# Routed rows placed in pages of 256 from a counter, the pages cleared during the first stage

## The diff under test

Every net has a counter of pages of 256 rows. When a batch's rows of a leaf don't fit in the leaf's open page, the leaf takes the next pages of the counter, so the rows of a net fill pages 0 to 46 in order and tile i of the second stage is page i. The buffer shrinks from 135,424 rows to 12,288 a net. The bookkeeping is 20 GpSimd and 10 VectorE steps a batch in the first stage (the last batch has 10 GpSimd steps), each a small instruction that waits for the one before; a table of the leaf of every page is made at the end of that stage with three TensorE transposes. All 141 pages are cleared in the first stage by transfers of 256 KB on SyncE's queue, two after each head's loads for the first 32 heads and one after each of the next 77. The table making, the clears and the placing of results are gone from the second stage. In the third, the split of the first batch's values into two parts moves from ahead of step 0 to step 1.

```diff
+        def clears_after(n):
+            fast = 2 * STEPS // QT * 2
+            if n < 0:
+                return []
+            ks = (2 * n, 2 * n + 1) if n < fast else (n + fast,)
+            return [k for k in ks if k < NETS * N_TILES]
...
                 for h in range(GH):
                     if 0 <= u + 1 < 2 * B:
                         load_stack(b, g, h)
+                    for k in clears_after(QT * u + h):
+                        clear(k // NETS, k % NETS, cleared_for(k))
...
+            def clear(i, n, r):
+                wait_alone(sp, s_nz, 6)
+                rows = xs[n][TILE * i:TILE * i + TILE, :].rearrange("(p j) c -> p (j c)", p=P)
+                sp.dma_start(rows, zeros[:]).then_inc(s_clear[r], 16)
...
                     for r, n, t in scatters(b, g, s):
                         pool.wait_ge(s_slot, r + 1)
+                        pool.wait_ge(s_clear[r], 16 * (pages_by(r) - (pages_by(r - 1) if r else 0)))
                         keep.scatter(pool, r, n, t, s_scat[r % 2])
+                    for r, k in paging(b, g, s):
+                        new_pages(r, k)
...
+            def new_pages(r, k):
+                if k == 0:
+                    nc.gpsimd.tensor_tensor(over[:], got[:], room, ALU.subtract).then_inc(s_page, 1)
...
+                if k == 9:
+                    nc.gpsimd.tensor_tensor(more[:], fresh[:], start, ALU.subtract).then_inc(s_page, 1)
...
+                if k == 19:
+                    nc.gpsimd.tensor_tensor(start, cap, base, ALU.add).then_inc(s_page, 1)
...
-            def slots(r, lag):
...
+            def place(r, k):
...
+                if k == 3:
+                    dve.wait_ge(s_page, PAGE * r + PAGE_MORE)
+                    nc.vector.tensor_tensor(row.rearrange("p (t n) l -> p t (n l)", n=NETS),
+                                            beyond.rearrange("p (t k) -> p t k", k=NCOL),
+                                            more[:].unsqueeze(1).to_broadcast([P, QT, NCOL]), ALU.mult).then_inc(s_place, 1)
...
             sp.wait_ge(s_set, SETUP)
             for k in range(TRANSFERS):
                 weight_transfer(sp, 0, k)
-            for n in range(NETS):
-                sp.dma_start(xs[n][SPARE:SPARE + TILE, :].rearrange("(p j) c -> p j c", p=P),
-                             zeros[:]).then_inc(s_spare, 16)
-            sp.wait_ge(s_tab, TAB_ZERO)
-            for q in range(4):
-                for at_row in loaded(mybir.EngineType.SP, zero_at, 4 * q, 4, SPARE - TILE):
-                    clear_end(sp, 0, at_row)
...
                     wait(sp, s_ft, j - X_TILES + 1)
-                    sp.dma_start(xr[:, j % X_TILES], xs[n][bass.ds(in_rows[n][i % GROUP], TILE), :]
+                    sp.dma_start(xr[:, j % X_TILES], xs[n][TILE * i:TILE * i + TILE, :]
...
-                if 40 <= j < 40 + B:
-                    places(j - 40)
...
-            for half in (0, 1):
-                val_part(0, half)
+                if g == 1:
+                    val_part(0, 0)
+                    val_part(0, 1)
```

More of the change, by code:

```diff
@@ L39 @@
 TAB = 48
-STRIDE = B * S + TILE
-SPARE = LEAVES * STRIDE
-IN_ROWS = SPARE + TILE
 OUT_ROWS = N_TILES * TILE
-THRESHOLDS = B * S // TILE
+IN_ROWS = (N_TILES + 1) * TILE
+AHEAD = 9
 TREE = 8
-PICK = 3
-SETUP = 4
+PICK = 2
+PLACE = 10
+PAGE = 20
+PAGE_MORE = 10
+SETUP = 3
 PIECES = 6
@@ L73 @@
 NODES_AT = (42, 58, 74, 90)
-TREE_AT, SCATTER_AT, SCATTER_EVERY = 27, 60, 4
+TREE_AT, PLACE_AT, SCATTER_AT, SCATTER_EVERY = 27, 56, 74, 4
+PLACE_STEPS = [0, 1, 2, 13, 14, 15, 17, 65, 66, 67]
 STACK_INC = 16 * 6
@@ L142, in __init__ @@
         self.neg_half = sb("neg_half", [P, QT])
[L143 to L147, removed]
         self.slot = sb("slot", [P, B, QT * NETS], mybir.dt.int32)
-        self.sel = sb("sel", [P, B, (QT + 1) * NETS, LEAVES], BF16)
+        self.tile_leaf = sb("tile_leaf", [1, NETS, TAB], mybir.dt.int32)
         self.y_at = (nc.sbuf_base + 31) // 32 * 32
@@ L224, in window_attention @@
         row = rest[:, 0:QT * NCOL].rearrange("p (t l) -> p t l", l=LEAVES)
+        sel = sb("sel", [P, (QT + 1) * NETS, LEAVES], BF16)
+        slot_f = sb("slot_f", [P, QT * NETS])
+        slot_more = sb("slot_more", [P, QT * NETS])
+        state = sb("state", [P, 7, NCOL])
+        count, cap, room, base, into, owner = (state[:, i] for i in range(6))
+        start = state[:, 6]
+        got = sb("got", [P, NCOL])
+        over = sb("over", [P, NCOL])
+        sums = sb("page_sums", [P, 3, NETS, AHEAD + LEAVES])
+        pages = sums[:, 0, :, AHEAD:]
+        whole = float(3 << 22)
+        first = sums[:, 2, :, AHEAD - 1:AHEAD - 1 + LEAVES]
+        fresh = sb("fresh", [P, NCOL])
+        more = sb("more", [P, NCOL])
+        step_a = sb("step_a", [P, NCOL])
+        step_b = sb("step_b", [P, NCOL])
+        step_c = sb("step_c", [P, NCOL])
+        leaf_id = sb("leaf_id", [P, NETS, LEAVES])
+        page_no = sb("page_no", [P, 1])
+        page_leaf = sb("page_leaf", [P, NETS])
+        zeros = sb("zeros", [P, 2 * C])
+        beyond = go[:].rearrange("p t k -> p (t k)")
         earlier = sb("earlier", [P, P], BF16)
@@ L282, in window_attention @@
         s_nz = sem("routing_constants")
-        s_tables = sem("counting_tables")
+        s_leaf_id = sem("leaf_numbers")
+        s_clear = [sem(f"pages_cleared_for_batch{r}") for r in range(B)]
+        s_state = sem("state_cleared")
+        s_place = sem("place_step")
+        s_page = sem("page_step")
+        s_owned = sem("page_leaf_ready")
+        s_lt = sem("page_leaf_transposed")
         s_small = sem("nodes_loaded")
@@ L307, in batches @@
             unit(B + 1, 0)
+            unit(B + 1, 1)
         def jobs(b, g, step, lag):
@@ L350, in route_job, with paging, placing @@
             return (r + 1, 1, JOBS[1].index(f"R{i}")) if i < 3 else (r + 2, 0, JOBS[0].index("R3"))
+        def paging(b, g, step):
+            for r in range(B):
+                now = STEPS * (2 * b + g - 2 * (r + 2)) + step - PLACE_AT
+                for k in range(PAGE if r < B - 1 else PAGE_MORE):
+                    if k // 2 == now:
+                        yield r, k
+        def placing(b, g, step):
+            for r in range(B):
+                now = STEPS * (2 * b + g - 2 * (r + 2)) + step - PLACE_AT
+                for k in range(PLACE):
+                    if PLACE_STEPS[k] == now:
+                        yield r, k
         def scatters(b, g, step):
@@ L365, in late, with pages_by, cleared_for @@
                         yield w, w % 2, h
+        def pages_by(r):
+            return NETS * (S * (r + 1) // TILE + LEAVES - 1)
+        def cleared_for(k):
+            return next(r for r in range(B) if k < pages_by(r))
+        def clears_after(n):
[4 more added lines that the diff above has]
+            return [k for k in ks if k < NETS * N_TILES]
         @block.sync
@@ L540, in unit @@
                         nc.gpsimd.tensor_copy(v_sum[1][:], v_sum[0][:, GH:HEADS, :]).then_inc(s_vsum1, 1)
+            def new_pages(r, k):
+                if k == 0:
+                    pool.wait_ge(s_state, 2)
+                    pool.wait_ge(s_jdone, before(ALL_JOBS, r + 2, 0, JOBS[0].index("K0")) + 1)
+                    wait(pool, s_place, PLACE * r)
+                else:
+                    pool.wait_ge(s_page, PAGE * r + k)
+                alone(pool)
+                wide = [t.rearrange("p (n l) -> p n l", l=LEAVES) for t in (over[:], fresh[:], step_a[:])]
+                if k == 0:
+                    nc.gpsimd.tensor_tensor(over[:], got[:], room, ALU.subtract).then_inc(s_page, 1)
+                if k == 1:
+                    nc.gpsimd.tensor_scalar(over[:], over[:], 1.0 / TILE, 0.5 - 0.5 / TILE,
+                                            ALU.mult, ALU.add).then_inc(s_page, 1)
+                if k == 2:
+                    nc.gpsimd.tensor_scalar(over[:], over[:], 0.0, whole, ALU.max, ALU.add).then_inc(s_page, 1)
+                if k == 3:
+                    nc.gpsimd.tensor_scalar(pages, wide[0], -whole, None, ALU.add).then_inc(s_page, 1)
+                if 4 <= k < 8:
+                    by, of, to = 1 << (k - 4), (0, 1, 2, 1)[k - 4], (1, 2, 1, 2)[k - 4]
+                    nc.gpsimd.tensor_tensor(sums[:, to, :, AHEAD - 1:AHEAD - 1 + LEAVES],
+                                            sums[:, of, :, AHEAD - 1:AHEAD - 1 + LEAVES],
+                                            sums[:, of, :, AHEAD - 1 - by:AHEAD - 1 - by + LEAVES],
+                                            ALU.add).then_inc(s_page, 1)
+                if k == 8:
+                    nc.gpsimd.tensor_scalar(wide[1], first, float(TILE), None, ALU.mult).then_inc(s_page, 1)
+                if k == 9:
+                    nc.gpsimd.tensor_tensor(more[:], fresh[:], start, ALU.subtract).then_inc(s_page, 1)
+                if k == 10:
+                    nc.gpsimd.tensor_tensor(sums[:, 0, :, AHEAD - 1], first[:, :, LEAVES - 1], pages[:, :, LEAVES - 1],
```

(139 more changed lines are left out.)

67 lines of the change are left out of this document (7 added, 60 removed).

## The program it belongs to

```python
x = layernorm(x + window_attention(x))     # x: (8, 1024, 256) f32, 16 heads of 16, window -32..31
# then, for each of three nets q, k, v, over all N = 8192 rows of x:
cur = zeros(N)
for _ in range(4):                         # a tree of 15 nodes chooses one of 16 leaves
    score = einsum('nd,nd->n', xf, node_w[cur]) + node_b[cur]
    cur = 2 * cur + 1 + (score >= 0)
leaf = cur - 15
out = relu(xf @ w1[leaf] + b1[leaf]) @ w2[leaf] + b2[leaf]     # 256 -> 64 -> 256
# then softmax(q k^T / 16) v within each batch, added to x, and layernorm again
```

## Baseline

| what | value |
|---|---|
| median of three runs | 2228.48 us |
| profiled execution | 2222.3 us, span 2220.6 us |
| busy: PE, DVE, ACT, POOL | 1949.8, 1609.8, 1349.6, 910.5 us |
| first stage, 320 to 1180 us: PE busy, DVE busy, DMA share, GB/s | 838.73 us, 688.35 us, 0.58, 109 |
| 1340 to 1360 us: PE busy, DMA share, GB/s | 0.00 us, 1.07, 337 |
| second stage, 1400 to 1500 us: PE busy, DVE busy, DMA share, GB/s | 75.97 us, 84.60 us, 0.93, 327 |
| transfers of zeros | 51 of 256 KB |
| bytes moved by DMA over the span | 280.94 MB |

### One profiled run, no edit

The page is one execution under the profiler, slowest core; times in us unless marked ns, Lnnn a source line. Parts: engine busy times, 40 slices in busy tenths (PEclk is TensorE's granted clock), DMA queues, the critical chain, the costliest instruction groups (busy, mean ns, idle before and its releaser), DMA issues. The chain is left out here.

```text
span 2220.6 us, 44618 instructions
## 1 busy us (share of the span) xinstructions
PE 1949.8 (88%) x14349; PEld 1548.5 (70%) x14349; DVE 1609.8 (72%) x4187; ACT 1349.6 (61%) x2511; POOL 910.5 (41%) x1400
## 2 busy tenths in 40 slices
PE   3899999999999999999999841867879489999997
PEld 2567767676677676676766641766768379999997
DVE  2687887977878868878778335797969267777775
ACT  2788887787777777877877302565746144444442
POOL 4432434455555545654554355000020746655611
PEclk8999999999999999999999655999989799999999
DMA  3556544745556475457454129989777323333311
GB/s 66 108 70 116 95 72 100 127 84 121 101 100 133 88 143 97 96 121 122 86 111 96 47 78 302 349 300 293 253 218 233 103 76 96 96 96 96 96 39 41
DMA packets 194337, 280.94 MB, mean 127 GB/s; under 512 B 46989, under 2 KB 107450, under 8 KB 194106
## 3 DMA queue, kind: packets, MB, share of 16 engines
q1 hardware_dynamic: 144362, 172.14, 37.7%
q0 software_dynamic: 29440, 68.98, 10.6%
q10 hardware_dynamic: 20304, 36.97, 4.5%
HBM read 104.16 MB, written 92.27 MB: 88 GB/s over the span
## 5 line engine op out<-in xcount | busy, mean ns | idle before, releaser
L1018 DVE CUSTOM_DVE_ANT_0 above<-p_half,above 128x512 f32<-128x512 f32 x1024 | 684.0, 683 | 203.0 <-ACT above L850 139.4
L850 ACT ACTIVATE above<-p_diff 128x512 f32<-128x512 f32 x1024 | 602.3, 606 | 206.5 <-PE p_diff L740 170.3
L740 PE MATMUL p_diff<-d_stack,q_stack 96*128 96x512 bf16 x1024 | 392.2, 386 | 21.4 <-DMA d_stack<-d_parts 13.8
L744 PE MATMUL p_half<-k_stack,q_stack 96*128 96x512 bf16 x1024 | 386.7, 380 | 11.9 <-DVE row_max L1018 8.9
L1391 POOL DMA_INDIRECT raw<-sorted_y,place x192 | 207.2, 1079 | 392.6 <-DMA sorted_y<-y_tile 337.4
L789 PEld LDWEIGHTS p_pv<-v_win,w_win 128*128 128x128 f32 x2048 | 299.4, 194 | 43.2 <-ACT w_win L875 3.8
L789 PE MATMUL p_pv<-v_win,w_win 128*128 128x34 f32 x2048 | 287.0, 265 | 1.0 <-ACT w_win L875 1.0
L156 POOL DMA_INDIRECT sorted_x<-y,slot x192 | 201.7, 1050 | 86.6 <-issue 49.3
L1647 ACT ACTIVATE pt_hi<-p_one 128x512 fp32r<-128x512 f32 x128 | 69.8, 596 | 269.0 <-PE p_one L1518 230.0
L740 PEld LDWEIGHTS p_diff<-d_stack,q_stack 96*128 96x128 bf16 x1024 | 137.6, 135 | 77.8 <-issue 32.5
L869 ACT ACTIVATE w_win<-p_win 128x512 f32<-128x512 f32 x256 | 154.3, 603 | 44.7 <-PE p_win L765 40.2
(11 more groups left out here) (222 smaller groups left out, 4986.5 us busy)
## 6 DMA issues: line engine op xcount, KB each, us to landing
x_tile<-sorted_x SPq DMA_DIRECT2D x141, 256.0 KB, 4.5
sorted_y<-y_tile ACTq DMA_DIRECT2D x141, 256.0 KB
q_stack<-q_parts SPq DMA_DIRECT2D x256, 96.0 KB
k_stack<-k_parts SPq DMA_DIRECT2D x256, 96.0 KB
sorted_x<-zeros SPq DMA_DIRECT2D x51, 256.0 KB, 4.4
d_stack<-d_parts SPq DMA_DIRECT2D x256, 48.0 KB
v_win<-v_tiles POOLq DMA_DIRECT2D x16, 544.0 KB, 5.1
v_win<-v_tiles POOLq DMA_DIRECT2D x32, 272.0 KB, 5.9
```

The lines of the kernel that those rows point to most:

```text
L740: nc.tensor.matmul(p_diff[s % 2][:], qs, d_stack[0:SPLIT_ROWS, h, :], start=True, stop=True).then_inc(s_diff, 1)
L744: nc.tensor.matmul(p_half[s % 3][:], qs, k_stack[0:SPLIT_ROWS, h, HALO + S // 2:HALO + S], start=True, stop=True).then_inc(s_half, 1)
L850: nc.scalar.activation(above[:, s % 4], p_diff[s % 2][:], ACT.Relu).then_inc(s_above, 1)
L1018: nc.vector.tensor_tensor_reduce(out=above[:, s % 4], in0=p_half[s % 3][:], in1=above[:, s % 4], scale=1.0, scalar=-3.0e38, op0=ALU.add, o ...
```

## On the chip

The edit cost 1.3% of the run time.

The changed kernel takes 2260.32 us (median of ten runs, 2246.41 to 2267.13) against 2229.93 us before (ten runs): a ratio of 1.0131, 95% interval 1.0106 to 1.0156. Slower by 1.3%, or 30 us. The profiled execution took 2257.61 us with a span of 2255.7 us, 35.1 us longer than before; the trace before is of an execution 7.6 us under its kernel's median and the one after of one 2.7 us under, so the traces differ by some 5 us more than the medians.

A forecast was written before the change was run, and what follows sets the result against it. TensorE was taken to bound the first stage, transfers the stage change, VectorE and transfers together the tile loop. Sum: 2228.5 - 6 (stage change) - 16 (tile loop) + 5 (first stage) = 2211 us, range 2192 to 2225 us.

The forecast's parts named there:

- The first stage: First stage: the 141 clears (36 MB) and about 3 us of VectorE work a batch mostly fit into slack; 5 us charged.
- this way to the other side: Clears sharing SyncE's queue hold TensorE 0.3 us at 128 heads: 38 us lost, about 2244 us; slower by over 0.5%: 0.08.
- the placing work: First stage: about 3 us of added VectorE work a batch mostly fits into slack, within the 5 us charged with the clears.
- The end of the first stage: Longer placing of the last batch, ten dependent GpSimd steps, some VectorE steps and a transpose: 7 us lost.
- The stage change: Between first two stages: without tables and clears 11.4 us open up, weights give perhaps 2, placing costs 7; net 6 gained.
- The 2 us by which the weights were to come sooner: Stage change: the weights, no longer met by clears, give back perhaps 2 us.
- The tile loop: Second stage: 10 us gained where VectorE placed results, 6 us in the 60 us before with clears; together 16 us.
- The later split of the values: Third stage: gives nothing, since GpSimd's 36 gathers in a row hold the first rstd until 1773.8 us.

## Looking back

### Why the prediction was wrong

The forecast was 2211 us, 19 us faster; the kernel took 2260.32 us, 30 us slower. The main cause is the place of the 141 page clears in SyncE's stream. SyncE loads the stacks of eight heads once a unit, in one stretch of some 38 us, and ScalarE's next split of q waits for the last of them. With two clears of 256 KB behind each head's loads the stretch took 50 us (109.2 to 158.9 us in unit 1); ScalarE then stood 12.1 us, and TensorE 11.2 us behind it and for some us more at a lower granted clock (0.89 from 160 to 200 us, against 1.00 before the change). With the clears moved behind the eighth head's loads, and nothing else changed, the kernel took 2224.11 us. That is level with the kernel before (ratio 0.9982, 0.996 to 1.0005), and not the gain that was forecast, as the end of the first stage takes back most of what the second stage gives.

**The first stage, charged with 5 us, lost 41.1 us: the step that failed.** The estimate set the stage's mean DMA share of 0.58 against 36 MB of clears and found room. The mean covers two kinds of time: about 40 us a unit in which the engines are nearly full with small packets, and the rest, in which SyncE is idle. The clears were put into the full one. The prediction named this way to the other side, the queue shared with the stack loads, and its total of 38 us is near the 41.1 us, but it gave this way little chance, and the total is near by luck, since it was spread as 0.3 us over 128 heads. In fact one wait a unit carries it, in the first units: delays of 11, 9, 9 and 3 us between the q splits of units 0 to 4, while there are two clears a head; 9 us more over the ten later units. The writes alone, added to the kernel before, put that stage's end 32.4 us back and the time at 2259.68 us. With a sixteenth of the bytes it was 6.0 us and 2235.36 us, with the writes issued by GpSimd 10.1 us and 2242.27 us: neither the issue nor the bytes alone, but full transfers in line with loads that are waited for. (GpSimd also issued its writes earlier, so the part of the queue is not isolated.) Of the 33 us lost in the first units, about 5.5 us are an estimate of the slower restart behind the waits, from the time between the first two q splits of units 1 to 3.

**That the placing work would mostly fit into slack: right as far as it shows.** With the clears out of the way, the attention of the changed kernel ends 5.8 us later than before, clears and placing work together. How the 9 us by which the changed kernel exceeds the writes alone divide between the two was not isolated.

**The end of the first stage, estimated at 7 us, took 17.1 us.** Placing the last batch took 5.8 us more (the rows' slots are written 7.6 us after the matrix product that counts the rows of each leaf gives its first result, against 1.8), and 4.6 us more passed from the slots to the next stage's first memset, for the page table. That is 10.4 us. The other 6.7 us lie before it: while the last batch's routing runs, two ScalarE copies in the routing wait 7.40 and 14.80 us, for something that the profile does not name, against 4.51 and 11.46 us before, together 6.2 us more. The kernel with the clears moved has the same 17 us (the second stage's first memset at 1351.12 us, 23.05 us late, of which 5.8 came earlier). As far as single traces show, the 6.7 us go with the placing and not with the clears: from the attention's end to the last decisions of the tree it took 56.7 us in the changed kernel and 56.8 with the clears moved, but 49.3, 43.8 and 49.3 us in the three kernels with the old placing and writes added (by SyncE, by SyncE at a sixteenth of the size, by GpSimd), against 50.0 before. What the waits are is open.

**The stage change, 13.4 us of it given back by the forecast, gave 10.2 us.** From the first memset to the first result tile it took 58.05 us before and 47.86 us after: the tile load and the clears of 8.28 us are off the chain and the weights' splitting ends last, as forecast. The 2 us by which the weights were to come sooner did not show: they took 28.6 us from the memset before and 28.3 us after. And from the last splitting to the first result tile it took 8.8 us, where 7.3 us lay between the first transpose and that tile before. With the longer end of the first stage this leaves a loss of 7 us where a gain of 6 was forecast.

**The tile loop, forecast at 16 us, gave 10.0 us, and 15.1 us with the clears moved.** The mechanism held: the stretch where VectorE had placed the results went from 10 tiles in 30 us to 13, and in the 96 us ahead of it, from which the clears are gone, 44 tiles were done for 40. The size is not known to better than some 5 us: the two loops of 10.0 and 15.1 us gain are the same instructions, and the unchanged loop of the old kernel took 335.2, 340.2, 339.3 and 335.9 us in four traces.

**The later split of the values was to give nothing.** GpSimd's run of gathers still holds the first rstd: it came 48.4 us after the first of these gathers before (1725.39 to 1773.79 us) and 48.4 us after the change (1762.93 to 1811.35 us). From there to the end 2.5 us were gained, small against the rest.

Summed over the trace, with 2.9 us gained in the third stage: 41.1 + 17.1 - 10.2 - 10.0 - 2.9 = 35.1 us.

### What to carry to other kernels

A mean DMA share says nothing about room beside a transfer that is waited for: look at the stretch in which the waited transfers are issued and at who waits for the last of them, and put background transfers of the same queue behind that one, where the issuing engine is idle. An in-order engine that waits for a transfer holds everything queued behind the wait, so one late load can reach an engine two steps away. When work moves out of a stage, count its new dependent steps at the end of the stage that takes it in: ten small GpSimd instructions in a row were 4.8 us here.

### What the runs showed that was not expected

- Where the clears stand decides 36 us of 2260 with the same bytes: 2260.32 us among the loads, 2224.11 us behind them.
- The same 141 writes of 256 KB delay the attention by 32.4 us from SyncE's queue and by 10.1 us from GpSimd's, issued somewhat earlier there.
- A wait of 11.2 us cost TensorE more than itself: a product that took 0.38 us took 0.61 us for some 7 us behind it.
- Sixteen clears in a row, behind the loads, ran at 330 to 410 GB/s, and TensorE was busy for 38.68 of the 40 us from 120 to 160 us. The DMA view of that kernel, 40 slices of 1.5 us from 100 us on:

```profile
DMA  0019879897898998887998998996489899999992
GB/s 0 0 63 296 192 211 112 85 101 93 98 97 119 123 97 137 105 100 127 102 94 107 126 98 111 141 104 75 56 102 102 87 330 410 399 410 403 376 371 94
```

The stack loads before it, from about 110 to 146 us, mostly run near 100 GB/s with the engines eight or nine tenths busy: a low rate in GB/s was no room.
